# DLRM tower on one core: the last chunk taken through products, pack and layers in two halves of 128 samples

### What is the reference?

```python
e = jnp.stack([tbl_0[ids[:, 0]], tbl_1[ids[:, 1]],
...
], axis=1)
combined = jnp.concatenate([dense_output[:, None, :], embeddings], axis=1)
interactions = jnp.einsum('bfd,bgd->bfg', combined, combined)
iu, ju = jnp.triu_indices(F, k=1)
interactions_flat = interactions[:, iu, ju]
z = jnp.concatenate([dense_output, interactions_flat], axis=1)
h = jnp.concatenate([z, r_dense_output], axis=1)
h = jnp.maximum(h @ W_top1 + b_top1, 0.0)   # 607 -> 512
h = jnp.maximum(h @ W_top2 + b_top2, 0.0)   # 512 -> 256
y = h @ W_top3                              # 256 -> 1
```

### What does the change do?

The last chunk (c = 7) becomes two units, v = 7 and v = 8, of 128 samples each. Its samples are dealt anew to the product groups, so that groups 0 to 3 make the first half and 4 to 7 the second. The four transposes of the second tile move out of the lookup stage, each behind one of the product groups 0 to 3. Each unit has its own part of E and of Z, its own two writes and twelve reads (SyncE issues six and GpSimd six; ScalarE issues none), its own split, layers, result and store. Unit 7's writes start when two rounds of products are out, unit 8's when all are. The layer matmuls of both units are 128 samples wide, and there are twice as many. Unit 7's layers are called behind the last product, unit 8's behind unit 7's result. The other chunks keep their work.

```diff
+QH = QS // 2
+UNITS = CHUNKS + 1
+def unit_columns(v):
+    return slice(0, CHUNK) if v < LAST else slice((v - LAST) * P, (v - LAST + 1) * P)
...
+def product_sample(c, q, r, m):
+    if c < LAST:
+        return q * QS + r * QR + m
+    half, r = divmod(r, ROUNDS // 2)
+    return half * P + q * QH + r * QR + m
...
-        def layer1_bank(c, n):
-            if c == LAST and n >= 2:
-                return Fps[:, n - 2, 0:CHUNK]
+        def layer1_bank(v, n):
+            if v >= LAST:
+                return (Lps[:, n, 0:P] if n < 2 else Fps[:, n - 2, 0:P])
             return Lps[:, n % 2, 0:CHUNK]
...
+            def pack(v):
+                n = unit_samples(v)
+                sp.wait_ge(products_out, ROUNDS * (v + 1) if v < LAST else ROUNDS * LAST + ROUNDS // 2 * (v - LAST + 1))
+                z = unit_in_dram(v).rearrange("(p x) -> p x", x=WRAPPED * n)
+                products = unit_products(v)
+                sp.dma_start(z[:, 0:F * n], products.rearrange("p g m -> p (g m)")).then_inc(
+                    z_rows if v < UNITS - 1 else z_rows_last, 16)
+                sp.dma_start(z[:, F * n:WRAPPED * n], products[:, 0:HALF, :].rearrange("p g m -> p (g m)")
+                             ).then_inc(z_wrapped if v < UNITS - 1 else z_wrapped_last, 16)
+                if v and v <= LAST:
+                    sp.wait_ge(xp_ready, v)
+                rows_in_dram(sp, v)
+                if v >= LAST:
                     for q in range(SQ):
-                        pair_piece(sp, c, 0, q).then_inc(xp_last[0], 16)
+                        pair_piece(sp, v, 0, q).then_inc(xp_last[v - LAST][0], 16)
+                    wrapped_in_dram(sp, v)
+                    for q in range(SQ // 2):
+                        pair_piece(sp, v, 1, q).then_inc(xp_last[v - LAST][1], 16)
...
+            pack(UNITS - 1)
...
-            for q in range(SQ):
-                pair_piece(pool, LAST, 2, q).then_inc(xp_last[2], 16)
+            for v in range(LAST, UNITS):
+                rows_in_dram(pool, v)
+                wrapped_in_dram(pool, v)
+                for q in range(SQ // 2, SQ):
+                    pair_piece(pool, v, 1, q).then_inc(xp_last_by_pool[v - LAST], 16)
+                for q in range(SQ):
+                    pair_piece(pool, v, 2, q).then_inc(xp_last[v - LAST][2], 16)
...
+            for v in range(LAST, UNITS):
+                for n in range(NB1):
+                    layer1_hi(v, n)
+                    layer1_whole(v, n)
+                layer2_out(v)
+                result_out(v)
...
+            for v in range(LAST, UNITS):
+                for i in range(KT):
+                    last_pair_parts(v, i)
+                for n in range(NB1):
+                    layer1_parts(v, n)
...
                 for wp, xp in PRODUCTS_OF_PARTS:
-                    last = pe.matmul(layer1_bank(c, n), W1[:, wp, i, n * P:(n + 1) * P], XPR[:, xp, i, :],
+                    last = pe.matmul(layer1_bank(v, n), W1[:, wp, i, n * P:(n + 1) * P], XPR[:, xp, i, unit_columns(v)],
                                      start=False, stop=(i == KT - 1 and xp == 1))
...
                     products(c, n)
+                    if c == LAST:
+                        transpose_group(c, 1, n)
...
-            for n in range(NB1):
-                layer1_dense(LAST, n)
-            for i in range(KT):
-                pe.wait_ge(xp_ready, LAST + i + 1)
-                for n in range(NB1):
-                    layer1_pairs(LAST, n, i)
+            pe.wait_ge(xp_ready, LAST + KT)
+            for n in range(NB1):
+                layer1(LAST, n)
             layer2(LAST, 0)
             layer2(LAST, 1)
             result(LAST)
+            v = UNITS - 1
+            for n in range(NB1):
+                pe.wait_ge(h1_out, LAST * NB1 + n + 1)
+                layer1_dense(v, n)
+            for i in range(KT):
+                pe.wait_ge(xp_ready, LAST + KT + i + 1)
+                for n in range(NB1):
+                    layer1_pairs(v, n, i)
+            layer2(v, 0)
+            layer2(v, 1)
+            result(v)
```

More of the change, by code:

```diff
@@ L43, with transposes_after @@
 TRANSPOSES_AFTER = {2: (0, 0), 3: (0, 1), 4: (0, 2), 5: (0, 3), 6: (1, 0), 7: (1, 1), 8: (1, 2), 9: (1, 3)}
[L44 to L49, removed]
 FBANKS = 3
 SPREADS = (U + 1) // 2
+def transposes_after(c, u):
+    fills = [TRANSPOSES_AFTER[u]] if u in TRANSPOSES_AFTER else []
+    return fills if c < LAST else [(h, t) for h, t in fills if h == 0]
+FILLS = [(_c, _fill) for _c in range(CHUNKS) for _u in range(U) for _fill in [("lookup", _u)] + transposes_after(_c, _u)]
+HALF_FILLS = len(FILLS)
+FILLS += [(LAST, (1, _t)) for _t in range(NT)]
+PLACE = {fill: i for i, fill in enumerate(FILLS)}
+NF = len(FILLS) // CHUNKS
 assert NF == U + TILES * NT and NG == 4 * NT
@@ L70, with unit_rows @@
 PRODUCTS_OF_PARTS = [(0, 0), (1, 0), (0, 1)]
+QH = QS // 2
+UNITS = CHUNKS + 1
+def unit_columns(v):
+    return slice(0, CHUNK) if v < LAST else slice((v - LAST) * P, (v - LAST + 1) * P)
+def unit_rows(v):
+    c = min(v, LAST)
+    return slice(c * CHUNK + unit_columns(v).start, c * CHUNK + unit_columns(v).stop)
+def product_sample(c, q, r, m):
[3 more added lines that the diff above has]
+    return half * P + q * QH + r * QR + m
 def dlrm_tower(nc, a, out):
@@ L173, in dlrm_tower @@
         z_wrapped = sem("z_wrapped")
+        z_rows_last = sem("z_rows_last")
+        z_wrapped_last = sem("z_wrapped_last")
         xp_landed = sem("xp_landed")
         z_rows = sem("z_rows")
-        xp_last = [sem(f"xp_last{i}") for i in range(KT)]
+        xp_last_by_pool = [sem(f"xp_last_by_pool{h}") for h in range(2)]
+        xp_last = [[sem(f"xp_last{h}_{i}") for i in range(KT)] for h in range(2)]
         xp_hi = sem("xp_hi")
@@ L196, in group_index, with fill_bank @@
             return (c * TILES + h) * NT + t
-        def fill_bank(fill):
-            return FILLS.index(fill) % FBANKS
-        def layer1_bank(c, n):
-            if c == LAST and n >= 2:
-                return Fps[:, n - 2, 0:CHUNK]
+        def fill_bank(c, fill):
+            return Fps[:, PLACE[c, fill] % FBANKS, :]
+        def layer1_bank(v, n):
+            if v >= LAST:
+                return (Lps[:, n, 0:P] if n < 2 else Fps[:, n - 2, 0:P])
             return Lps[:, n % 2, 0:CHUNK]
@@ L221, in last_of_group, with unit_samples, unit_in_dram, rows_in_dram @@
             return LIDX_GROUPS[g][1] - 1
[L223 to L233, removed]
+        def unit_samples(v):
+            return QS if v < LAST else QH
+        def unit_in_dram(v):
+            flat = Z[min(v, LAST) % 2].rearrange("p x -> (p x)")
+            size = P * WRAPPED * unit_samples(v)
+            return flat[(v == UNITS - 1) * size:][0:size]
+        def rows_in_dram(eng, v):
+            if v < UNITS - 1:
+                eng.wait_ge(z_rows, 16 * (v + 1))
+            else:
+                eng.wait_ge(z_rows_last, 16)
+        def wrapped_in_dram(eng, v):
+            if v < UNITS - 1:
+                eng.wait_ge(z_wrapped, 16 * (v + 1))
+            else:
+                eng.wait_ge(z_wrapped_last, 16)
+        def unit_products(v):
+            if v < LAST:
+                return E
+            h = v - LAST
+            return late[:, h * F * QH:(h + 1) * F * QH].rearrange("p (g m) -> p g m", g=F)
+        def pairs_in_dram(v, i, q):
+            n = unit_samples(v)
+            pitch = WRAPPED * n
+            flat = unit_in_dram(v)
+            first = (q * QUAD + i * FK) * pitch + (i * FK + 1) * n
+            step = pitch + n
+            return flat[first:first + FK * step].rearrange("(f x) -> f x", x=step)[:, 0:HALF * n].rearrange(
+                "f (d m) -> f d m", m=n)
+        def pair_piece(eng, v, i, q):
+            n = unit_samples(v)
+            first = unit_columns(v).start + q * n
+            return eng.dma_start(XP[:, i, first:first + n], pairs_in_dram(v, i, q))
         block = ctx.enter_context(nc.Block())
@@ L273, in pack @@
                         if i:
-                            sp.wait_ge(z_wrapped, 16 * (c + 1))
+                            wrapped_in_dram(sp, v)
                         for q in range(SQ):
-                            pair_piece(sp, c, i, q).then_inc(xp_landed, 16)
+                            pair_piece(sp, v, i, q).then_inc(xp_landed, 16)
             sp.dma_start(first_ids32, a["lookup_ids"][:, 0:CHUNK]).then_inc(first_ids_landed, 16)
@@ L351, in lookup_out @@
                 act.wait_ge(looked_up, looked_up_by(c, u, HALVES - 1))
-                act.activation(features[:, :, u], Fps[:, fill_bank(fill), 0:CHUNK], ACT.Copy
+                act.activation(features[:, :, u], fill_bank(c, fill)[:, 0:CHUNK], ACT.Copy
                                ).then_inc(features_out, 1)
@@ L359, in transpose_out @@
                 act.activation(features[:, h * P:(h + 1) * P, slot:slot + n],
-                               Fps[:, fill_bank((h, t)), 0:n * P].rearrange("d (f b) -> d b f", f=n),
```

(150 more changed lines are left out.)

13 lines of the change are left out of this document (1 added, 12 removed).

### What does the profiler show before the change?

How to read it: one execution, slowest core, us unless ns; L and a number is a source line. 1 busy time by engine, 2 the same in 40 slices (tenths; PEclk the granted TensorE clock), 3 DMA queues, 4 the chain that set the end, 5 groups by cost and what they waited for, 6 DMA issues and landing times.

```text
span 378.3 us, 14291 instructions
## 1 busy us (share of the span) xinstructions
PE 336.0 (89%) x6250; PEld 310.8 (82%) x6250; DVE 246.2 (65%) x727; ACT 173.3 (46%) x293; POOL 252.5 (67%) x267
## 2 busy tenths in 40 slices
PE   3766559987999999999999999999999999999556
PEld 2766549986889998999989988999899998998454
DVE  5999835977359943897189835894389718942021
ACT  5756222643426553555345442655255534544304
POOL 5777777777777777777777777777777777700020
PEclk9999988996999999999999999999999999999969
DMA  7866542663226422553235322652255224500310
GB/s 201 229 172 179 172 111 52 214 193 77 63 62 208 133 65 67 198 126 80 73 137 157 112 72 56 211 138 56 68 197 133 78 69 140 145 9 3 142 38 0
DMA packets 35066, 43.85 MB, mean 116 GB/s; under 512 B 16935, under 2 KB 27065, under 8 KB 35005
## 3 DMA queue, kind: packets, MB, share of 16 engines
q1 hardware_dynamic: 22636, 25.07, 21.1%
q0 software_dynamic: 8320, 16.92, 18.1%
q10 hardware_dynamic: 4048, 0.97, 1.2%
HBM read 32.39 MB, written 10.53 MB: 113 GB/s over the span
## 4 chain that ended last, share of the span: by engine, by line
PE 72%; POOL 8%; DMA 6%; issue 6%; ACT 5%; SPq 2%; DVE 1%; ACTq 0%; DVEq 0%
PE Fps L595 30%; PE Gps L618 14%; PE Lps L638 9%; POOL X L329 8%; PE Fps L605 6%; PE Mps L651 5%; PE Lps L633 4%; SPq L233 2%; PE Mps L656 2%; PE Mps L663 2%; DMA Z<-late 2%; ACT XT L367 1%; DMA wraw<-in_w_pairs_dram 1%; DMA wraw<-in_w_dram 1%; ACT XT L352 1%
## 5 line engine op out<-in xcount | busy, mean ns | idle before, releaser
L329 POOL DMA_INDIRECT X<-in_tbl_dram,idx x256 | 249.2, 973 | 79.8 <-issue 77.1
L498 DVE TENSOR_SCALAR onehot<-lidx,rows 125x256 fp32r<-125x256 f16 x640 | 200.9, 387 | 55.1 <-PE Fps L595 53.4
L595 PE MATMUL Fps<-onehot,tbl 125*128 125x256 f32 x1280 | 176.4, 291 | 11.7 <-ACT XT L359 7.0
L595 PEld LDWEIGHTS Fps<-onehot,tbl 125*128 125x128 f32 x1280 | 161.1, 194 | 17.5 <-ACT XT L359 8.2
L352 ACT ACTIVATE XT<-Fps 128x256 f32<-128x256 f32 x80 | 53.4, 710 | 58.7 <-PE Fps L595 56.3
L618 PE MATMUL Gps<-XT 128*32 128x27 f32 x4096 | 55.5, 197 | 6.0 <-issue 4.7
L618 PEld LDWEIGHTS Gps<-XT 128*32 128x32 f32 x4096 | 46.7, 111 | 16.4 <-issue 6.5
L359 ACT ACTIVATE XT<-Fps 128x512 f32<-128x512 f32 x64 | 47.9, 748 | 5.8 <-PE Fps L605 5.8
L605 PE MATMUL Fps<-ident,X 128*128 128x128 f32 x256 | 39.4, 276 | 9.1 <-DMA X<-in_tbl_dram,idx 6.7
L638 PE MATMUL Lps<-XPR,W 117*128 117x256 f32 x270 | 39.3, 292 | 8.7 <-DVE XPR L572 8.7
L374 ACT ACTIVATE late<-Gps 128x432 f32<-128x432 f32 x32 | 30.3, 947 | 31.0 <-PE Gps L618 30.4
(11 more groups left out here) (44 smaller groups left out, 112.3 us busy)
## 6 DMA issues: line engine op xcount, KB each, us to landing
Z<-late SPq DMA_DIRECT2D x8, 864.0 KB, 3.6
late<-in_lookup_tables_dram SPq DMA_DIRECT2D x10, 448.0 KB
X<-in_tbl_dram,idx POOLq DMA_INDIRECT x256
Z<-late SPq DMA_DIRECT2D x8, 416.0 KB
lidx<-ids_dram SPq DMA_DIRECT2D x7, 384.0 KB, 4.5
lidx<-ids_dram SPq DMA_DIRECT2D x7, 256.0 KB, 3.4
late<-Z SPq DMA_DIRECT2D x60, 29.2 KB
D<-in_dense_dram SPq DMA_DIRECT2D x8, 128.0 KB
```

Of the source, the lines that this page charges most:

```text
L329: pool.indirect_dma_start(X[:, i % XGROUPS, n, :], None, a[f"tbl_{GATHERED[s]}"], bass.IndirectOffsetOnAxis(idx[:, c * TILES + h, s:s + 1], 0)
L498: last = dve.tensor_scalar(onehot[u % ONEHOTS][:, k, :], lidx[0:VP, u, :], rows[:, k:k + 1], None, ALU.is_equal)
L595: last = pe.matmul(Fps[:, fill_bank(fill), 0:CHUNK], tbl[:, u, part, k, :], onehot[u % ONEHOTS][:, k, :], start=(k == 0 and part == 0), st ...
```

### How long did it take before?

| what | value |
|---|---|
| time, median of 3 (lowest to highest) | 382.29 us (381.52 to 384.1) |
| profiled execution, its own time | 380.42 us |
| its span in the profile | 378.3 us |
| mean granted TensorE clock, share of full | 0.972 |
| busy: TensorE, its weight load | 336.0 us (89%), 310.8 us (82%) |
| busy: VectorE, ScalarE, GpSimd | 246.2 (65%), 173.3 (46%), 252.5 us (67%) |
| chain that ended last: PE, POOL, DMA | 72%, 8%, 6% |

### Did it help?

The kernel now needs 4.0% more time.

| | before | changed |
|---|---|---|
| time, median (lowest to highest) | 381.9 us (381.43 to 384.1) | 397.75 us (395.65 to 400.04) |
| ratio, 95% interval | | 1.0395 (1.0349 to 1.0441): slower |
| profiled execution: its time, span | 380.42, 378.3 us | 396.87, 395.1 us |
| mean granted TensorE clock | 0.972 | 0.933 |

The kernel became about 4% slower. Executions over 1.5% above the fastest of the same kernel are left out of every ratio. All of the loss is behind the last product. From the start of ScalarE's last eviction of products to the end of the span it was 378.3 - 353.91 = 24.4 us before, and is 395.1 - 353.64 = 41.5 us now.

The account below looks back on a forecast made before the run. TensorE bounds the kernel from 357 us: 144 x 0.24 = 34.6 us, about 3 us of waits and 1.6 us at the end, ending near 396 us against 378.3; 399 us in measured time, range 378 to 404.

Parts of the forecast that it names:

- the narrow matmul falls to the plain fp32 price, 0.24 us: Layers behind the last product: 128-column fp32r matmuls cost 0.24 us each, 144 take 34.6 us; slower by over 1%: chance 0.58.
- middle case: Layers of both units: at 0.11 us a matmul the doubled count eats the earlier start, about 382 us; within 1%: 0.20.
- The forecast's own row: Profile before: a plain fp32 matmul of 256 columns takes two records of 0.26 us, so 128 columns about 0.24 us.
- three prices of a matmul: 128-column layer matmul: 0.24 us (likeliest), 0.11 us (between) or 0.065 us (half the 256-column cost).
- The strongest way to the other side: Layers of both units: a narrow matmul costs half, 0.065 us, time near 375 us; faster by over 1%: chance 0.22.
- TensorE starts unit 7's layers some 7 us earlier, at 357 us: Behind the last product: unit 7's write and reads lie under the products, its operands ready at about 357 us.
- half of the last write saves 1.5 us, six reads on SyncE cost as much: Last write and reads: half the bytes removes about 1.5 us; six reads instead of four give it back for the middle k-tile.
- unit 8's operands are split at 364.3 us: Chain behind the last product: unit 8's operands split at about 364.3 us, 1.3 us earlier than before.
- the moved transposes cancel: Transposes moved behind product groups: 4 x 0.44 us, no net effect on the time.
- The step that held: Tail: TensorE is the limit from 357 us on, through 144 layer matmuls, forecast as 34.6 us.

### Why the time was predicted well, and the mechanism wrongly

The forecast was 399 us, slower by over 1% with a chance of 0.58; measured were 397.75 us. The sum came out within 2 us, but its deciding step gave the wrong reason, and the nearness of the figure is luck.

**The main cause.** In the tail of the changed kernel TensorE works through 144 layer matmuls at half clock. Each streams 128 columns and takes 0.213 us; before, 256 columns took 0.12 us at full clock. Two things act together. First, halving the columns of an fp32r matmul with 128-column weights saved next to nothing: 0.213 us for either width at half clock, 0.112 against 0.12 us at full clock. Second, the clock fell to 0.5 while TensorE waited for the reads, as it did before the change, but under narrow matmuls it did not come back in over 30 us, though TensorE was busy nearly all the time. Narrow matmuls alone, put into the kernel before, lengthened the part behind the last product from 24.4 to 40.4 us; the whole change made it 41.5 us. With the changed kernel's gap filled by 40 unused 256-column matmuls, that part took 27.0 us and the kernel 383 to 386 us in six of ten executions. So 14.5 us of the 17.1 us are the clock, which agrees with 144 x (0.213 - 0.112) = 14.5 us (the smaller differences between the two tails, up to 0.8 us each, cancel). With the filled gap the tail is still 2.6 us longer than before, though the kernel before paid for its clock too: until about 367 us some 15 of its matmuls took 0.213 us instead of 0.12 us, an estimated 1.4 us. Both come, by estimate, from the count: 144 matmuls at 0.112 us are 16.1 us, against 7.2 us for the 60 that stood behind the wait before, 8.9 us more, and the earlier start takes back about 5 us of it.

**Step: "the narrow matmul falls to the plain fp32 price, 0.24 us".** Failed. It costs 0.112 us at full clock, which is the price of the 128-column transposes, 0.11 us, that the forecast had listed and used only for its middle case. It was 0.213 us in the changed kernel for want of clock. The wrong reason gave nearly the right figure because half clock doubles a matmul that costs as much as one of twice its width: 144 x 0.24 = 34.6 us were forecast, 144 x 0.213 = 30.7 us came. The plain fp32 matmul is no guide at either clock: layer 3's, of 128 columns, took 1.01/2 = 0.5 us in the changed kernel at half clock and 0.60/2 = 0.30 us at full clock with the gap filled (the end of the last one included). The forecast's own row, two records of 0.26 us for 256 columns, halves to 0.26 us and not to 0.24 us, and its sum, 357 + 34.6 + 3 + 1.6 = 396.2 us, is 17.9 us over 378.3 and not 17. Three errors cancelled in part: TensorE started 1.6 us later than forecast, the 144 matmuls took 3.9 us less, and the waits and the end took 5.3 us instead of 4.6 us.

**Step left out: the clock.** The profile of before had the sign: the granted clock was 0.54 between 360 and 365 us and 0.78 between 365 and 370 us, in just the stretch where the change puts its matmuls. The forecast weighed three prices of a matmul and held the clock fixed in all of them. Its middle case, 0.11 us and about 382 us, had the right price and missed the time by 16 us, 14.5 us of it for that reason.

**The strongest way to the other side: half the price, 375 us.** It did not happen at either clock. Even with the gap filled, in the six executions that took 383 to 386 us, the changed kernel was no faster than before: ratio 1.0043 (1.0001 to 1.0084).

**Step: TensorE starts unit 7's layers some 7 us earlier, at 357 us.** It was 5.4 us, at 358.58 instead of 363.99 us. Unit 7's writes have half the bytes, but the one that landed last took 4.23 us (208 KB), and the larger one 4.1 us (432 KB), where 864 KB took 3.44 us before. GpSimd began its reads 1.21 us after the last write had landed, with nothing in the profile to show what it waited for.

**Step: half of the last write saves 1.5 us, six reads on SyncE cost as much.** From the start of the write to the first read it was 358.38 - 354.88 = 3.5 us before and 357.69 - 354.94 = 2.75 us after: 0.75 us saved, not 1.5. The six reads took SyncE 4.69 us instead of 3.14 us, 1.55 us more, as forecast. Neither mattered, as the next step shows.

**Step: unit 8's operands are split at 364.3 us.** Failed: they were split by 371.43 us. The reads were not late: from 364 us on the DMA engines moved nothing. VectorE took the split from 369.96 us on, right behind the last of unit 7's layer 1 parts, which stand ahead of it in VectorE's program and waited for evictions behind TensorE at half clock. It cost nothing, since TensorE came to unit 8 only at 375.90 us.

**Step: the moved transposes cancel.** Right: the last eviction of products began at 353.64 us against 353.91 us. The layers of the chunk before start 2.2 us earlier (334.53 instead of 336.77 us). The transposes, now behind the products, and a stop of 1.45 us that TensorE makes among the last products (0.67 us before) take that back.

**The step that held.** TensorE is the limit from the first unit's operands on: its 144 matmuls, 1.7 us between the units and 3.6 us at the end account for all but 0.5 us of the changed kernel's tail from 358.6 us on.

The Trainium skill, "TensorE: Matmul & The Clock Gate", section "LDWEIGHTS (loading the stationary operand)", gives the load of a weight tile as its columns divided by 1.2, in ns; for 128 columns an estimate by that page is 107 ns. The trace agrees at full clock, where the narrow matmul took 112 ns; at half clock it took 213 ns. That the weight load is what sets this floor was not tested here. The same page, section "What's actually happening", says that the clock is throttled by default and that activity releases it. The traces agree in that the clock fell while TensorE waited and came back to 1.00 under wide matmuls; under narrow ones that followed a wait it stayed at 0.50, with TensorE busy 5.00 of 5.00 us.

### What carries over to other kernels?

Before a matmul's moving side is halved to overlap two halves, its price at the new width has to be known: here 128 columns cost what 256 cost, so the split doubled TensorE's work instead of spreading it. Where such a part follows a wait, look at the granted clock by stretch in the profile before: a clock of 0.5 there is paid by whatever comes first, and here the 128-column matmuls stayed in it to the end. To tell the clock from the price, fill the gap with unused wide matmuls, and compare the same instruction at both clocks; as a remedy the fill was not reliable here, with four of ten executions at 392 to 399 us.

### What did the runs show of the hardware?

- An fp32r matmul with 128-column weights: 256 columns 0.12 us and 128 columns 0.112 us at a clock of 1.0; 0.213 us for both at 0.5.
- After a wait of TensorE the clock stayed at 0.50 for 29 us with 27.3 us of busy TensorE under 128-column matmuls. Under 256-column ones it was back: with all 144 wide, about 4 us after they had begun (362.04 us, full from 366 us on), and with only the first 48 wide, 6.5 us after (359.55 us, full from 366 us on).
- A narrow stream can run at either clock. In one profiled execution it kept 1.0 for 20 us where it was handed 1.0, and in the changed kernel's it kept 0.5 for over 30 us where it was handed 0.5. When the gap was filled, four of ten executions still took 8 to 15 us longer at a lower mean clock; with all matmuls wide, all ten lay within 384.63 and 389.32 us.
- Computing unused columns can pay: doubling the columns of all 144 matmuls took the kernel from 397.75 to 386.7 us (the kernel before took 381.9 and 383.06 us beside them).
